# Two transformer layers on one core: the gate's weights in a buffer of their own, narrow products by halves of time

**Profile.** One profiled execution on the slowest core, in us unless ns is written; L12 is line 12 of the kernel. 1 busy time (PEld: TensorE's weight loads), 2 busy tenths in 40 slices (PEclk: granted clock), 3 DMA queues, 4 the chain that ended last, 5 costly groups with the idle time before them and its releaser, 6 DMA issues.

```text
span 2110.4 us, 28769 instructions
## 1 busy us (share of the span) xinstructions
PE 1915.6 (91%) x11028; PEld 1308.7 (62%) x11028; DVE 1440.4 (68%) x2437; ACT 867.2 (41%) x2028; POOL 495.4 (23%) x239
## 2 busy tenths in 40 slices
PE   6789999999999999698999999999999999995667
PEld 4566666666666665565666757666666667654433
DVE  3466676766766733148877778779689788787782
ACT  3466666666667735122232332332432332321222
POOL 2233334333333322111212202211212112122100
PEclk9899999999999999899999999999999999998779
DMA  7000000100002012555463654654644535525221
GB/s 211 26 1 26 11 26 11 36 26 11 26 11 76 21 65 80 183 182 191 127 203 127 204 182 147 219 164 156 208 161 154 197 130 186 196 96 166 77 85 55
DMA packets 157536, 235.30 MB, mean 111 GB/s; under 512 B 25352, under 2 KB 73224, under 8 KB 157400
## 3 DMA queue, kind: packets, MB, share of 16 engines
q1 hardware_dynamic: 132024, 212.60, 30.6%
q10 hardware_dynamic: 25376, 20.86, 3.1%
HBM read 191.48 MB, written 41.96 MB: 111 GB/s over the span
## 4 chain that ended last, share of the span: by engine, by line
PE 41%; DVE 7%; issue 4%; DMA 2%; ACT 2%; POOL 2%; ACTq 1%; DVEq 0%; POOLq 0%; SPq 0%
PE b_f_bank L1782 9%; PE b_a_bank L1805 8%; PE b_f_bank L1772 7%; PE b_c_bank L1815 6%; DVE b_ring L2092 3%; PE b_c_bank L1805 3%; PE b_y_bank L1865 2%; DVE b_ring L2081 2%; PE b_a_bank L1838 1%; PE b_a_bank L1944 1%; DMA b_o<-b_o_all 1%; POOL b_mixed L1694 1%; DVE b_ring L2099 1%; DMA b_o_all<-b_osum 1%; PE b_f_bank L1880 1%
## 5 line engine op out<-in xcount | busy, mean ns | idle before, releaser
L409 POOL TENSOR_TENSOR a_prob<-a_prob,a_rowinv 128x1024 f32<-128x1024 f32 x128 | 242.2, 1893 | 505.2 <-DVE a_rowinv L864 505.1
L1096 ACT ACTIVATE a_prob<-a_score,a_low 128x256 f32<-128x256 f32 x512 | 253.6, 498 | 226.8 <-DVE a_low L856 226.8
L2092 DVE TENSOR_TENSOR_SCAN b_ring<-b_ws,b_ring 128x1028 f32<-128x1028 f32 x128 | 312.4, 2481 | 3.0
L1805 PE MATMUL b_a_bank<-b_mixed,b_shared 128*128 128x256 f32 x768 | 191.7, 411 | 53.7 <-issue 49.3
L1772 PE MATMUL b_f_bank<-k_hT_early,k_w_early 128*128 128x256 f32 x896 | 208.1, 386 | 4.1 <-DVE k_enc_early L2187 2.9
L1805 PEld LDWEIGHTS b_a_bank<-b_mixed,b_shared 128*128 128x128 f32 x768 | 159.1, 209 | 83.0 <-issue 56.5
L1782 PE MATMUL b_f_bank<-k_w_early 128*128 128x512 f32 x448 | 200.2, 597 | 0.0
L856 DVE CUSTOM_DVE_ANT_0 a_score<-a_score,a_fill 128x256 f32<-128x256 f32 x512 | 196.7, 449 | 4.8 <-DVE a_score L843 0.3
L1772 PEld LDWEIGHTS b_f_bank<-k_hT_early,k_w_early 128*128 128x128 f32 x896 | 168.3, 191 | 42.8 <-issue 21.9
L2081 DVE TENSOR_TENSOR b_ring<-b_ks,b_vs 128x2048 f32<-128x2048 f32 x64 | 182.2, 2847 | 16.7 <-issue 16.7
L1694 POOL TENSOR_TENSOR b_mixed<-b_mixed,b_xaT 128x1024 f32<-128x1024 f32 x40 | 114.1, 2868 | 331.1 <-DVE b_mixed L2109 331.1
(11 more groups left out here) (193 smaller groups left out, 2932.3 us busy)
## 6 DMA issues: line engine op xcount, KB each, us to landing
k_w_early<-in_w_dram SPq DMA_DIRECT2D x64, 1024.0 KB, 5.3
b_vs<-b_v_all SPq DMA_DIRECT2D x32, 512.0 KB, 4.7
b_shared<-in_Wv_dram SPq DMA_DIRECT2D x8, 1024.0 KB, 6.4
b_shared<-in_Wk_dram SPq DMA_DIRECT2D x8, 1024.0 KB, 5.1
b_shared<-in_Wg_dram SPq DMA_DIRECT2D x8, 1024.0 KB, 10.1
b_shared<-in_Wo_dram SPq DMA_DIRECT2D x8, 1024.0 KB, 6.0
b_shared<-in_Wfk_dram SPq DMA_DIRECT2D x8, 1024.0 KB, 5.2
b_shared<-in_Wfv_dram SPq DMA_DIRECT2D x8, 1024.0 KB, 5.2
```

The source lines that it names most:

```text
L409: nc.gpsimd.tensor_tensor(two, two, inv.to_broadcast([P, 2 * TT, SEQ]), ALU.mult)\
L1096: last = nc.scalar.activation(prob[:, slot, a * SEQ:(a + 1) * SEQ], score[:, j, a * SEQ:(a + 1) * SEQ], ACT.Exp, bias=low[:, head, a:a + 1 ...
L1805: last = nc.tensor.matmul(tile(name, k)[:, m * SEQ:(m + 1) * SEQ], w[:, c, (2 * k + m) * P:(2 * k + m + 1) * P], act[:, c, :], start=(c == ...
L2092: last = nc.vector.tensor_tensor_scan(x_, flat(ws[:, :, :]), x_, 0.0, ALU.mult, ALU.add)
```

**Old kernel.**

| what | value |
|---|---|
| time, median of 3 runs | 2117.7 us (2114.84 to 2118.09) |
| span of the profiled execution | 2110.4 us |
| TensorE busy | 1915.6 us, 91% |
| VectorE busy | 1440.4 us, 68% |
| ScalarE busy | 867.2 us, 41% |
| GpSimd busy | 495.4 us, 23% |
| moved by DMA | 235.30 MB, mean 111 GB/s |
| loads of Wg | 8 of 1024 KB, median 10.1 us from issue to landing |

**Task.**

```python
xa = _ln(x, ln1_w, ln1_b)
sx = shifted(xa) - xa
xxx = tanh((xa + sx * maa_x) @ maa_w1).reshape(b, l, 5, 32)
xxx = einsum('blfd,fde->blfe', xxx, maa_w2)
xm = xa[:, :, None] + sx[:, :, None] * (maa_stack + xxx)
xk, xw, xv, xr, xg = (xm[:, :, j] for j in range(5))
w = exp(-exp(time_decay + tanh(xw @ td_w1) @ td_w2))
r, k, v = xr @ Wr.T, xk @ Wk.T, xv @ Wv.T
g = silu(xg @ Wg.T)
# a scan over time of 16 x 16 states of 32 heads with r, k, v, w and u,
# then a group norm, times g, @ Wo.T, and a second network with Wfk, Wfr, Wfv
```

**Change tried.** Wg leaves the shared buffer and gets its own, loaded once in the first round together with Wfr, which is no longer among the weights that the first projection waits for. To make room `z` and `gT` become one buffer, and the padded and doubled columns of `maa_w1` and `td_w1` go. The fifth part of t1 (32 rows) and td1 (64 rows) are made by `narrow`: the first half of time goes to one set of output rows, the second half to the next, in column tiles. `by_halves` (td2, mix4) now runs over all four groups of channels for each half of time, so it has eight products of 128 positions for four of 256; VectorE's and ScalarE's readers of these tiles follow.

```diff
-        SHARED = {"Wk": 0, "Wo": 0, "Wfv": 0, "Wv": 1, "Wg": 1, "Wfk": 1}
+        SHARED = {"Wk": 0, "Wo": 0, "Wfv": 0, "Wv": 1, "Wfk": 1}
...
-        W = {n: sb(n, P, CG, DM) for n in ("Wr", "Wfr")}
+        W = {n: sb(n, P, CG, DM) for n in ("Wr", "Wfr", "Wg")}
...
-        maa_w1 = sb("maa_w1", P, CG, 2 * P)
+        maa_w1 = sb("maa_w1", P, CG, MIX * MIX_RANK)
...
-        td_w1 = sb("td_w1", P, CG, P)
+        td_w1 = sb("td_w1", P, CG, DECAY_RANK)
...
-        kT, vT, rT, gT = (sb(n, P, CG, SEQ) for n in ("kT", "vT", "rT", "gT"))
+        kT, vT, rT, z_gT = (sb(n, P, CG, SEQ) for n in ("kT", "vT", "rT", "z_gT"))
+        z = gT = z_gT
...  SyncE
-                    load_shared("Wv", (d, "kk", 1) if d is not None else (a - 1, "g", 1) if a > 0 else None)
+                    load_shared("Wv", (d, "kk", 1) if d is not None else (a - 1, "v", 1) if a > 0 else None)
                     load_shared("Wk", (d, "kv", 1) if d is not None else (a - 1, "k", 1) if a > 0 else None)
+                    if a == 0:
+                        for name in ("Wg", "Wfr"):
+                            sp.dma_start(W[name][:, :, :], T[name].rearrange("(c p) n -> p c n", p=P))\
+                                .then_inc(late_weights_in, 16)
...
-                    load_shared("Wg", (a, "v", 1))
...
-                    load_shared("Wfk", (a, "g", 1) if a is not None else (d, "kk", 1))
+                    load_shared("Wfk", (a, "v", 1) if a is not None else (d, "kk", 1))
...
-            for name in ("Wr", "Wfr"):
-                sp.dma_start(W[name][:, :, :], T[name].rearrange("(c p) n -> p c n", p=P)).then_inc(weights_in, 16)
+            sp.dma_start(W["Wr"][:, :, :], T["Wr"].rearrange("(c p) n -> p c n", p=P)).then_inc(weights_in, 16)
...  TensorE
             def by_halves(b, name, rank, weight_of, act_of):
...
-                for m in range(2):
+                for cg in range(CG):
                     for k in range(2):
                         rows = slice(k * rank, (k + 1) * rank)
-                        last = nc.tensor.matmul(tile(name, k)[:, m * SEQ:(m + 1) * SEQ], weight_of(rows, 2 * k + m),
-                                                act_of(rows), start=True, stop=True)
-                        if m == 1:
+                        last = nc.tensor.matmul(tile(name, k)[:, cg * (SEQ // 2):(cg + 1) * (SEQ // 2)],
+                                                weight_of(rows, cg), act_of(rows), start=True, stop=True)
+                        if cg == CG - 1:
                             last.then_inc(full_sem(name), 1)
+
+            def narrow(bank, at, rank, weight_of, act):
+
+                for cg in range(CG):
+                    for half in range(2):
+                        last = nc.tensor.matmul(bank[half * rank:(half + 1) * rank, at:at + SEQ // 2], weight_of(cg),
+                                                act[:, cg, half * (SEQ // 2):(half + 1) * (SEQ // 2)],
+                                                start=(cg == 0), stop=(cg == CG - 1))
+                return last
...
-                    for m in range(2):
-                        for cg in range(CG):
-                            last = nc.tensor.matmul(tile("t1", 0)[:, m * SEQ:(m + 1) * SEQ],
-                                                    maa_w1[:, cg, m * P:(m + 1) * P], z[:, cg, :],
-                                                    start=(cg == 0), stop=(cg == CG - 1))
-                    last.then_inc(full_sem("t1"), 1)
+                    for cg in range(CG):
+                        nc.tensor.matmul(tile("t1", 0)[:, 0:SEQ], maa_w1[:, cg, 0:P], z[:, cg, :],
+                                         start=(cg == 0), stop=(cg == CG - 1))
+                    narrow(tile("t1", 0), SEQ, MIX_RANK, lambda cg: maa_w1[:, cg, P:P + MIX_RANK], z)\
+                        .then_inc(full_sem("t1"), 1)
...
-                    for cg in range(CG):
-                        last = nc.tensor.matmul(tile("td1", 0)[:, 0:SEQ], td_w1[:, cg, :], mixed[:, 1, cg, :],
-                                                start=(cg == 0), stop=(cg == CG - 1))
-                    last.then_inc(full["a"].sem, 1)
+                    narrow(tile("td1", 0), 0, DECAY_RANK, lambda cg: td_w1[:, cg, :], mixed[:, 1, :, :])\
+                        .then_inc(full["a"].sem, 1)
...
                 def gate(tiles):
                     pe.wait_ge(mix_made.sem, mix_made.at(a, 5))
-                    project_T(a, "g", loaded("Wg", a), mixed[:, 0, :, :], tiles)
+                    pe.wait_ge(late_weights_in, 16 * N_LATE_DMAS)
+                    project_T(a, "g", W["Wg"], mixed[:, 0, :, :], tiles)
...  VectorE
+                if f == 4:
+                    half = slice(k * (SEQ // 2), (k + 1) * (SEQ // 2))
+                    for c in range(CG):
+                        last = nc.vector.scalar_tensor_tensor(out=mixed[:, 0, c, half],
+                                                              in0=tile("mix4", k)[:, c * (SEQ // 2):(c + 1) * (SEQ // 2)],
+                                                              scalar=col("stack4", c), in1=sx[:, c, half],
+                                                              op0=ALU.add, op1=ALU.mult)
+                    last.then_inc(empty_sem("mix4"), 1)
+                    return
...
                     dve.wait_ge(sx_made.sem, sx_made.at(a, 1))
+                    dve.wait_ge(g_out.sem, g_out.at(a, 0))
...  ScalarE
-                    nc.scalar.activation(t1[:, :, :], tile("t1", 0)[:, :].rearrange("p (m t) -> p m t", m=2), ACT.Tanh)\
+                    nc.scalar.activation(t1[:, :], tile("t1", 0)[:, 0:SEQ], ACT.Tanh)
+                    nc.scalar.activation(t1_last[:, :], tile("t1", 0)[0:2 * MIX_RANK, SEQ:SEQ + SEQ // 2], ACT.Tanh)\
                         .then_inc(empty_sem("t1"), 1)
```

More of the change, by code:

```diff
@@ L1252, in recurrent_block @@
         mixed = sb("mixed", P, 2, CG, SEQ)
-        z = sb("z", P, CG, SEQ)
-        t1 = sb("t1", P, 2, SEQ)
-        tdt = sb("tdt", P, SEQ)
-        kT, vT, rT, gT = (sb(n, P, CG, SEQ) for n in ("kT", "vT", "rT", "gT"))
+        t1 = sb("t1", P, SEQ)
+        t1_last = sb("t1_last", 2 * MIX_RANK, SEQ // 2)
+        tdt = sb("tdt", P, SEQ // 2)
+        kT, vT, rT, z_gT = (sb(n, P, CG, SEQ) for n in ("kT", "vT", "rT", "z_gT"))
+        z = gT = z_gT
         wT = sb("wT", P, CG, SEQ + 1)
@@ L1405, in recurrent_block @@
         weights_in = sem("weights_in")
-        pads_made = sem("pads_made")
+        late_weights_in = sem("late_weights_in")
         state_turned = sem("state_turned")
@@ L1492, in recurrent_block @@
         block = ctx.enter_context(nc.Block())
-        N_MAA_DMAS = 5
-        N_WEIGHT_DMAS = 4 + 2
+        N_MAA_DMAS = 4
+        N_WEIGHT_DMAS = 3 + 1
+        N_LATE_DMAS = 2
         @block.sync
@@ L1664, in _ @@
                 sp.sem_inc(tally.sem, tally.at(1, 1))
[L1665 to L1670, removed]
+            sp.dma_start(maa_w1[:, :, :], T["maa_w1"].rearrange("(c p) n -> p c n", p=P)).then_inc(maa_in, 16)
             sp.dma_start(maa_w2[:, 0, :], T["maa_w2"][0:4, :, :].rearrange("f d n -> (f d) n")).then_inc(maa_in, 16)
@@ L1673, in _ @@
                 sp.dma_start(maa_w2[half * MIX_RANK:(half + 1) * MIX_RANK, 1, :], T["maa_w2"][4, :, :]).then_inc(maa_in, 16)
+            sp.dma_start(td_w1[:, :, :], T["td_w1"].rearrange("(c p) n -> p c n", p=P)).then_inc(weights_in, 16)
             for half in range(2):
-                sp.dma_start(td_w1[:, :, half * DECAY_RANK:(half + 1) * DECAY_RANK],
-                             T["td_w1"].rearrange("(c p) n -> p c n", p=P)).then_inc(weights_in, 16)
                 sp.dma_start(td_w2[half * DECAY_RANK:(half + 1) * DECAY_RANK, :], T["td_w2"]).then_inc(weights_in, 16)
-            for name in ("Wr", "Wfr"):
-                sp.dma_start(W[name][:, :, :], T[name].rearrange("(c p) n -> p c n", p=P)).then_inc(weights_in, 16)
+            sp.dma_start(W["Wr"][:, :, :], T["Wr"].rearrange("(c p) n -> p c n", p=P)).then_inc(weights_in, 16)
             for tally in (bv_out, g_out, o_out, out_out):
@@ L1686, in _ @@
         def _(pool):
-            nc.gpsimd.memset(maa_w1[:, :, :], 0.0).then_inc(pads_made, 1)
             nc.gpsimd.memset(wT[:, :, 0:1], 0.0)
@@ L1838, in mix_pair @@
                         last = nc.tensor.matmul(tile(f"mix{f}", k)[:, m * SEQ:(m + 1) * SEQ],
-                                                maa_w2[rows, 0, c * P:(c + 1) * P], t1[rows, 0, :], start=True, stop=True)
+                                                maa_w2[rows, 0, c * P:(c + 1) * P], t1[rows, :], start=True, stop=True)
                         if m == 1:
@@ L2002, in body @@
                     by_halves(a, "mix4", MIX_RANK, lambda rows, cg: maa_w2[rows, 1, cg * P:(cg + 1) * P],
-                              lambda rows: t1[rows, 1, :])
+                              lambda rows: t1_last[rows, :])
                 if s is not None and f is None:
@@ L2472, in body @@
                     act.wait_ge(*filled(a, "td1", 0))
```

(9 more changed lines are left out.)

**Outcome.** Faster: a run takes 2.3% less time than it did.

The changed kernel took 2069.85 us (2067.17 to 2072.96) against 2117.89 us before: 48.0 us less, a ratio of 0.977 (95% interval 0.976 to 0.979). Predicted were 2068 us.

The account below looks back on a forecast made before the run. TensorE was taken to set the pace in the second layer's steady rounds, gapless except where the gate's projection begins. Gains of 30 + 9 + 3 + 8 = 50 us gave 2068 us, range 2048 to 2092 us.

Parts of the forecast that it names:

- wait and slow start, about 7 us in a round: Second layer's steady round: gate waits 3.97 us, first tile takes 6.62 for 3.62 us; loading Wg once removes both from TensorE.
- some 5 us of it are kept: Gate's VectorE product moves forward only by its idle time, 44.4 us over eight batches, about 5 us each.
- six such rounds: Steady rounds of the second layer counted as gaining from Wg loaded once, together about 30 us.
- Forecast 9 us: Last gate: it waits 16.72 us, but VectorE limits more there, so 9 us are counted as gain.
- 3 us from a shorter early queue: First round: with Wg and Wfr off its early queue, about 3 us gained.
- net 1.2 us per batch: Narrow products: savings on t1 and td1 less give-back by td2 and mix4; about 8 us in all.
- t1 and td1 save 0.8 us each: Narrow products t1 and td1: if two column tiles overlap, each saves some 0.8 us.
- td2 and mix4 give 0.2 us back each: Halved products td2 and mix4: each costs about 0.2 us more, taken off the narrow products' savings.
- near 1507 us: Gate's operand `mixed` in a steady round: after mix4, four VectorE operations and one GpSimd addition, ready near 1507 us.
- two reasons for Wg's lateness: Wg's reload cannot start before v's projection frees the shared buffer, and stands queued behind the load of `o`.
- The rival forecast: Doubled short products add about 7 us per batch, VectorE holds most of the gate's gain: near 2130 us; slower: 0.04.

**Why the prediction was right, and where its steps were off.**

**Main cause.** The gate waited for its weights. They were loaded again in every round, 1 MB in the short stretch between v's last product and the gate, in which the scan's result and `v` also go out to memory and come back. With only Wg in a buffer of its own the kernel took 2077.92 us against 2118.54 before: 40.6 of the 48.0 us. The narrow products alone, with Wg still reloaded, gave 9.2 us, and there TensorE stood waiting for Wg's load for 42.9 us in seven of the eight rounds.

**What the wait cost.** The forecast said: wait and slow start, about 7 us in a round, leave TensorE's path, and only some 5 us of it are kept, since VectorE can move forward no further than it had stood idle. The end of each gate is marked by the last products behind it, which wait for VectorE's product with the gate. Over the five steady rounds between this mark in one round and the next (1081.33 to 1821.61 us before, 1081.70 to 1788.42 after) a round fell from 148.06 to 141.34 us; with Wg's buffer alone it was 143.00, 5.06 us less. So the 5 us came out, but not for the reason that was given. The 7 us were those of the one round that had been read; the mean of these five was 3.93 us of waiting and 1.75 us of slow start, and 1.1 us of waiting for GpSimd remains in the changed kernel. That leaves about 4.6 us to be gained, without any limit by VectorE. In these rounds of the changed kernel TensorE was busy for 697.65 of 706.72 us and VectorE for 593.41, so nothing shows that VectorE held a part of the gain back. The slow start is the granted clock: 0.54 in the tile behind a wait of 3.97 us, 1.00 behind one of 1.11 us. The forecast counted six such rounds; the sixth begins ahead of the first of these marks and is in the next point but one.

**The last gate.** Forecast 9 us. From that same mark in the last steady round to the last gate's, the time fell from 148.62 to 137.28 us, by 11.3; with the buffer alone to 138.47, by 10.2. About 2 us of this come back: from there to the end the kernel took 140.2 us before and 142.5 after. Of this 1.4 us lie in one group of sixteen products near the end, 8.54 us at a granted clock of 0.83 for 7.13 us at 1.00. Why the clock differs there was not tested.

**The first round: the reason failed, and the other half took back what came in its place.** Forecast were 3 us from a shorter early queue. That step failed. The first wait of k's projection did not move (3.40 us before, 3.37 after): in both kernels that projection begins about 0.25 us after GpSimd's first addition into `mixed` has ended (884.64 after 884.39 us, 886.15 after 885.89). As far as the trace shows its operand, and not the queue, set its start.

With Wg's buffer alone the stretch from the second layer's first product to the mark of the second gate, where the five rounds begin, does fall by 3.0 us, from 225.03 to 222.01 us, but not by the first round. There the first gate's wait fell from 3.66 to 1.25 us, and then TensorE waited for VectorE's product with the gate, as it had not done before (TensorE's timeline with Wg's buffer alone):

```profile
932.13 7.17 PE L1810 MATMUL b_a_bank<-b_mixed,b_Wg 128*128 128x256 f32 x32 [1.25 <-POOL b_mixed L1699]
939.14 1.03 PE L1829 MATMUL b_a_bank<-b_mixed,k_u_head 128*128 128x256 f32 x4
941.83 1.13 PE L1829 MATMUL b_a_bank<-b_mixed,k_u_head 128*128 128x256 f32 x4 [1.66 <-DVE b_z_gT L2272]
```

In this one round VectorE did hold the gain: the products behind the gate were done, and the next begun, 87.70 us after the layer's first product, for 87.91 before. The 3.0 us are what is left of the second gate's 5.3 us (its wait fell from 3.95 to 1.11 us, its first tile from 6.16 to 3.72) after 2.3 us had been lost ahead of it. That the size of the forecast came back is luck.

The whole change gains nothing in that stretch (225.03 us before, 225.02 after), because the narrow products by themselves lose 3.0 us there. A second step that failed is thus "net 1.2 us per batch" for all eight batches. In the first round the halved mix4 makes eight short VectorE operations of 2.16 us in all, for four of 1.66, and behind them GpSimd's addition and VectorE's `k*v` run in the other order. GpSimd's and VectorE's timelines, before:

```profile
930.02 3.01 POOL L1694 TENSOR_TENSOR b_mixed<-b_mixed,b_xaT 128x1024 f32<-128x1024 f32 x1 [19.70 <-DVE b_mixed L2109]
```

```profile
929.79 1.22 DVE L2260 TENSOR_TENSOR b_mixed<-b_kT,b_rT 128x1024 f32<-128x1024 f32 x1
930.93 4.26 DVE L2081 TENSOR_TENSOR b_ring<-b_ks,b_vs 128x2048 f32<-128x2048 f32 x1
```

and after:

```profile
931.63 5.21 POOL L1691 TENSOR_TENSOR b_mixed<-b_mixed,b_xaT 128x1024 f32<-128x1024 f32 x1 [20.25 <-DVE b_mixed L2114]
```

```profile
931.40 1.22 DVE L2274 TENSOR_TENSOR b_mixed<-b_kT,b_rT 128x1024 f32<-128x1024 f32 x1
932.53 2.29 DVE L2085 TENSOR_TENSOR b_ring<-b_ks,b_vs 128x2048 f32<-128x2048 f32 x1
```

Before, VectorE's product `k*v` took 4.26 us and GpSimd's addition 3.01; after, VectorE took 2.29 and GpSimd 5.21. Where it meets no such product the same addition takes 2.17 us. So one of the two stands still while the other works, and after the change it is the one that the gate waits for: 3.95 us, then both of its tiles at a mean clock of 0.72, 9.87 us where they took 7.14. The page SBUF — State Buffer of the Trainium skill, section Who interferes with whom, says that a VectorE instruction with two inputs in SBUF contends with a GpSimd instruction that reads SBUF. The four durations agree with that. What decides which of them goes first is not shown: GpSimd's addition is recorded 0.91 us ahead of `k*v` before the change and 0.90 us ahead after it. It came out as after the change in all three kernels with the narrow products (5.21 us for the addition), and as before with Wg's buffer alone (3.01 us). No run changed the order of these two operations alone.

**The narrow products.** Forecast: t1 and td1 save 0.8 us each, td2 and mix4 give 0.2 us back each. The traces show 0.87 us for t1, 0.79 for td1 (1.82 us became 1.03), and at most 0.03 us given back by each halved product (1.07 became 1.10). So two column tiles do overlap, and the 0.4 us of give-back was the term that was too large. TensorE's timeline of td1, before and after; what follows it begins at 1465.77 and at 1452.62 us:

```profile
1463.95 1.89 PE L1970 MATMUL b_a_bank<-b_mixed,b_td_w 128*128 128x256 f32 x8
```

```profile
1451.60 1.09 PE L1856 MATMUL b_a_bank<-b_mixed,b_td_w 128*64 128x128 f32 x16
```

The page TensorE: Matmul & The Clock Gate of the Trainium skill, Part 3, on packing small matmuls, says that products in different column tiles run at the same time; it has 2.38 times for three tiles of 32 columns. Here td1's eight products of 128 positions, in two tiles of 64, took 1.03 us, as against 1.82 for four of 256: the trace agrees. For 1.2 us forecast, a steady round gained 1.23 us by the narrow products alone, with Wg still reloaded (148.06 to 146.83), and 1.66 us on top of Wg's own buffer (143.00 to 141.34), where the four changes of the products themselves come to 1.6. The first rounds took 3.0 us of it back.

**When the gate's operand is ready.** The forecast put it near 1507 us. In fact GpSimd first adds `bv` to `o` and only then makes `mixed`, which ends at 1508.40 us (GpSimd's timeline before):

```profile
1502.94 2.35 POOL L1723 TENSOR_TENSOR b_o<-b_o,b_bv 128x1024 f32<-128x1024 f32 x1 [19.27 <-DMA b_o<-b_o_all]
1505.25 3.15 POOL L1694 TENSOR_TENSOR b_mixed<-b_mixed,b_xaT 128x1024 f32<-128x1024 f32 x1
```

That step was left out. So about 1.1 us of the old wait of 3.97 us was GpSimd's, and it is the 1.11 us wait that remains in the changed kernel.

**The queue.** The forecast gave two reasons for Wg's lateness: the shared buffer, and its place behind the load of `o`. With the load moved ahead of `o`, in the old buffer, the kernel took 2110.45 us, only 8.1 less. The steady rounds gained nothing (148.03 us for 148.06), since `o` then came as late as Wg had; the last gate gained 10.3 us, of which the end gave a part back. So in the steady rounds the place in the queue was a fact of the trace but not a cause that could be lifted by itself. The bytes are free elsewhere: with Wg loaded again in each of the first seven rounds, but after the gate, the kernel took 2072.52 us.

**How near the number came.** 2068 us forecast and 2069.85 measured are nearer than the terms. For the stretch up to the mark of the second gate the forecast has some 10 us (3 for the first round, 5 for one steady round, 1.2 for each of two batches), and the traces show none. The traces of before and after are 42.2 us apart and the medians 48.0, and the account by rounds above is of the traces; where the other 6 us lie is not shown (the spans of the kernel before differ among themselves by 13.6 us).

The rival forecast, narrow products that neither overlap nor hide their weight loads and 2130 us, did not come about.

**What to carry to other kernels.**

A wait in front of weights that are reloaded in each round is worth its own length, plus the slow clock behind it, less the wait for whatever comes next latest. Take the mean of several rounds and not the one that was read: here 3.93 and 1.75 less 1.11, about 4.6 us, and 5.06 us a steady round came back with the weights in their own buffer. The idle time of the engine that must follow (VectorE, 44.4 us over eight batches, 5.6 each) came out near this as well, but that it was the limit of a steady round is not shown. Before a load is moved ahead in a queue, see which stores and loads the same stretch already carries: a wait can change its name and keep its length. When one engine's instructions are cut into shorter ones, look at whom the next operation will meet on another engine: here the order of two of them turned round and cost the first gate about 2.7 us of waiting and as much of slow clock, against the kernel with Wg's buffer alone.

**What was not expected of the hardware.**

- One 1 MB load issued next to smaller stores slowed them to about twice or more: `v`'s store of 512 KB from 2.9 to 6.8 us, the scan's stores of 128 KB from 2.5 to 5.3 us.
- Halving the positions of products that already run in pairs of row tiles, and so doubling their number, cost almost nothing: 16 instructions in 1.10 us for 8 in 1.07 us.
- Which of two operations was blocked, VectorE's `k*v` or GpSimd's addition, changed though their recorded starts kept their distance to 0.01 us (0.91 and 0.90): 4.26 and 3.01 us became 2.29 and 5.21 us.
